# Finding each expert's first 64 tokens over columns that stand for four tokens each

## The diff under test

A product replaces the turning: `vals` is now 1 or 0, and the matmul with `weight` adds four neighbouring tokens with the weights 8, 4, 2, 1. Its 512 columns stay in one PSUM bank, and the copy by ScalarE is gone. `fill_slots` adds to each column that isn't zero a rank that falls with its place, takes the 64 largest of 512 columns, takes rank and code apart into four arrays of single tokens, and takes the 64 largest of those 256 columns. What follows (the two halves side by side) is as before. One constant goes and three come, one of them 512 values spread over all partitions.

```diff
+PACK = 4
+GROUPS = P // PACK
+COLS = NT // 2 * GROUPS
+EMPTY, APART = -float(2 ** PACK // 2), float(2 * 2 ** PACK)
...
                     for p in range(GT // 2):
-                        m = pe.transpose(b_vals[v][:, p * P:(p + 1) * P],
-                                         vals[:, v, 2 * p:2 * p + 2, :].rearrange("p j e -> p (j e)"), k.ident[:, :])
-                    m.then_inc(r_valsT, 1)
+                        q = GT // 2 * g + p
+                        m = pe.matmul(b_code[:, q * GROUPS:(q + 1) * GROUPS],
+                                      vals[:, v, 2 * p:2 * p + 2, :].rearrange("p j e -> p (j e)"), k.weight[:, :],
+                                      start=True, stop=True)
+                    m.then_inc(r_coded, 1)
...
-                g = n - 3
-                if 0 <= g < groups:
-                    act.wait_ge(r_valsT, g + 1)
-                    act.activation(k.found[:, g * 2 * P:(g + 1) * 2 * P], b_vals[g % 2][:, 0:2 * P], ACT.Copy).then_inc(r_found, 1)
...
-                    dve.scalar_tensor_tensor(out=vals[:, v, :, :], in0=marked[:, v, :, :], scalar=TAKEN,
-                                             in1=stretch(k.countdown[:, GT * g:GT * g + GT], E),
-                                             op0=ALU.is_equal, op1=ALU.mult).then_inc(r_vals_s, 1)
+                    dve.tensor_scalar(vals[:, v, :, :], marked[:, v, :, :], TAKEN, None, ALU.is_equal).then_inc(r_vals_s, 1)
...
     def vector(dve):
-        dve.wait_ge(k.r_found, NT // GT)
-        first_of(dve, k.found[:, :], best, s_max, s_rep)
+        coded = bank(2)[:, 0:COLS]
+        dve.wait_ge(k.r_coded, NT // GT)
+        dve.scalar_tensor_tensor(out=filled[:, :], in0=coded, scalar=0.0, in1=k.group_rank[:, :],
+                                 op0=ALU.is_gt, op1=ALU.mult).then_inc(s_unpacked, 1)
+        dve.wait_ge(s_unpacked, 1)
+        dve.scalar_tensor_tensor(out=entry[:, :], in0=coded, scalar=EMPTY, in1=filled[:, :],
+                                 op0=ALU.add, op1=ALU.add).then_inc(s_unpacked, 1)
+        dve.wait_ge(s_unpacked, 2)
+        first_of(dve, entry[:, :], group, s_max0, s_rep0, EMPTY)
+
+        dve.wait_ge(s_max0, rounds)
+        dve.tensor_scalar(round4[:, :], group[:, :], 1.0 / APART, ROUND, ALU.mult, ALU.add).then_inc(s_unpacked, 1)
+        dve.wait_ge(s_unpacked, 3)
+        dve.tensor_scalar(token4[:, :], round4[:, :], ROUND, float(PACK), ALU.subtract, ALU.mult).then_inc(s_unpacked, 1)
+        dve.wait_ge(s_unpacked, 4)
+        dve.scalar_tensor_tensor(out=code[:, 0, :], in0=token4[:, :], scalar=-APART / PACK, in1=group[:, :],
+                                 op0=ALU.mult, op1=ALU.add).then_inc(s_unpacked, 1)
+        dve.tensor_scalar(last4[:, :], token4[:, :], k.half_rank[:, 0:1], None, ALU.add).then_inc(s_unpacked, 1)
+        for n in range(PACK):
+            weight = 2 ** (PACK - 1 - n)
+            dve.wait_ge(s_unpacked, 6 + 3 * n - (n > 0))
+            dve.tensor_scalar(bit[:, n, :], code[:, n, :], EMPTY + weight, None, ALU.is_ge).then_inc(s_unpacked, 1)
+            dve.wait_ge(s_unpacked, 7 + 3 * n)
+            if n < PACK - 1:
+                dve.scalar_tensor_tensor(out=code[:, n + 1, :], in0=bit[:, n, :], scalar=-float(weight), in1=code[:, n, :],
+                                         op0=ALU.mult, op1=ALU.add).then_inc(s_unpacked, 1)
+            dve.scalar_tensor_tensor(out=single[:, n, :], in0=last4[:, :], scalar=-float(n), in1=bit[:, n, :],
+                                     op0=ALU.add, op1=ALU.mult).then_inc(s_unpacked, 1)
+        dve.wait_ge(s_unpacked, 5 + 3 * PACK)
+        first_of(dve, single[:, :, :].rearrange("p n s -> p (n s)"), best, s_max, s_rep)
         dve.wait_ge(s_backc, 1)
         first_of(dve, both[:, :], first[:, 0, :], s_max2, s_rep2)
...
-        "countdown": (T - P * np.arange(NT).reshape(2, NT // 2).T.reshape(1, NT) - p[:, None]).astype(np.float32),
+        "weight": np.where(p[:, None] // PACK == np.arange(GROUPS), 2.0 ** (PACK - 1 - p[:, None] % PACK), 0.0).astype(np.float32),
+        "group_rank": (APART * (COLS - np.arange(COLS))).astype(np.float32),
+        "half_rank": np.where(p < CAP, T // 2, 0)[:, None].astype(np.float32),
```

More of the change, by code:

```diff
@@ L1097, in route @@
         (r_xn, r_xnT, r_xnTc, r_log, r_best_s, r_neg_s,
-         r_marked_s, r_ex_s, r_vals_s, r_chosen_s, r_total_s, r_share_s, r_w, r_valsT, r_found
+         r_marked_s, r_ex_s, r_vals_s, r_chosen_s, r_total_s, r_share_s, r_w, r_coded
          ) = z.sems(
              "r_xn r_xnT r_xnTc r_log r_best_s r_neg_s r_marked_s r_ex_s "
-             "r_vals_s r_chosen_s r_total_s r_share_s r_w r_valsT r_found")
-        b_turn, b_log, b_vals = [bank(0), bank(1)], [bank(5), bank(6)], [bank(2), bank(3)]
-        k.r_found, k.r_xn, k.r_w = r_found, r_xn, r_w
+             "r_vals_s r_chosen_s r_total_s r_share_s r_w r_coded")
+        b_turn, b_log, b_code = [bank(0), bank(1)], [bank(5), bank(6)], bank(2)
+        k.r_coded, k.r_xn, k.r_w = r_coded, r_xn, r_w
         groups = NT // GT
@@ L1163, in step @@
                     pe.wait_ge(r_vals_s, g + 1)
-                    if g >= 2:
-                        pe.wait_ge(r_found, g - 1)
                     for p in range(GT // 2):
-                        m = pe.transpose(b_vals[v][:, p * P:(p + 1) * P],
-                                         vals[:, v, 2 * p:2 * p + 2, :].rearrange("p j e -> p (j e)"), k.ident[:, :])
-                    m.then_inc(r_valsT, 1)
+                        q = GT // 2 * g + p
[3 more added lines that the diff above has]
+                    m.then_inc(r_coded, 1)
             return step
@@ L1227, in step @@
                     if g >= 2:
-                        dve.wait_ge(r_valsT, g - 1)
+                        dve.wait_ge(r_coded, g - 1)
                         dve.wait_ge(r_w, g - 1)
-                    dve.scalar_tensor_tensor(out=vals[:, v, :, :], in0=marked[:, v, :, :], scalar=TAKEN,
-                                             in1=stretch(k.countdown[:, GT * g:GT * g + GT], E),
-                                             op0=ALU.is_equal, op1=ALU.mult).then_inc(r_vals_s, 1)
+                    dve.tensor_scalar(vals[:, v, :, :], marked[:, v, :, :], TAKEN, None, ALU.is_equal).then_inc(r_vals_s, 1)
                     dve.wait_ge(r_ex_s, GT * (g + 1))
@@ L1271, in fill_slots @@
     z = Scope(nc, stack, "right")
+    filled, entry = z.sb("s_filled", [P, COLS]), z.sb("s_entry", [P, COLS])
+    group = z.sb("s_group", [P, CAP])
+    round4, token4 = z.sb("s_round4", [P, CAP]), z.sb("s_token4", [P, CAP])
+    last4, code = z.sb("s_last4", [P, CAP]), z.sb("s_code", [P, PACK, CAP])
+    bit, single = z.sb("s_bit", [P, PACK, CAP]), z.sb("s_single", [P, PACK, CAP])
     best = z.sb("s_best", [P, CAP])
@@ L1277, in fill_slots, with first_of @@
     empty, name = z.sb("s_empty", [P, NP_E]), z.sb("s_name", [P, NP_E])
-    (s_max, s_rep, s_turn, s_turnc, s_back, s_backc, s_max2, s_rep2, s_dup, s_last, s_value_s, s_empty_s,
+    (s_max0, s_rep0, s_unpacked, s_max, s_rep, s_turn, s_turnc, s_back, s_backc, s_max2, s_rep2, s_dup, s_last, s_value_s, s_empty_s,
      s_name_s, s_token, s_move
      ) = z.sems(
-         "s_max s_rep s_turn s_turnc s_back s_backc s_max2 s_rep2 s_dup s_last s_value_s s_empty_s s_name_s "
+         "s_max0 s_rep0 s_unpacked s_max s_rep s_turn s_turnc s_back s_backc s_max2 s_rep2 s_dup s_last s_value_s s_empty_s s_name_s "
          "s_token s_move")
     rounds = CAP // 8
-    def first_of(dve, found, best, max_done, rep_done):
+    def first_of(dve, found, best, max_done, rep_done, gone=0.0):
         for r in range(rounds):
@@ L1292, in first_of @@
                 dve.wait_ge(max_done, r + 1)
-                dve.match_replace(found, best[:, 8 * r:8 * r + 8], found, 0.0).then_inc(rep_done, 1)
+                dve.match_replace(found, best[:, 8 * r:8 * r + 8], found, gone).then_inc(rep_done, 1)
     def sync(sp):
@@ L1302, in sync @@
         sp.wait_ge(k.r_w, NT // GT)
-        sp.wait_ge(k.r_found, NT // GT)
+        sp.wait_ge(k.r_coded, NT // GT)
         sp.wait_ge(k.rows_set, 32 * (NT // GT))
@@ L1611, in program @@
         k.gate = z.sb("gate", [P, KC, E])
-        k.countdown = z.sb("countdown", [P, NT])
+        k.weight, k.group_rank, k.half_rank = z.sb("weight", [P, GROUPS]), z.sb("group_rank", [P, COLS]), z.sb("half_rank", [P, 1])
         k.row_number, k.spare_row, k.second = z.sb("row_number", [P, NP_E]), z.sb("spare_row", [P, NP_E]), z.sb("second", [P, 1])
@@ L1629, in program @@
         k.more_gu, k.more_d = z.sb("e_more_gu", [P, MORE_E, 4, KC, 2 * I]), z.sb("e_more_d", [I, MORE_E, 4, D])
-        k.found = ring.sb("found", [P, T // 2])
         s = fill_slots(nc, ins, k, bank, stack)
@@ L1644, in program @@
             (k.norms[:, :], ins["head_norms"]), (k.kind[:, :], ins["key_kind"]), (k.head_mask1[:, :], ins["head_mask1"]),
-            (k.gate[:, :, :], ins["gate_t"].rearrange("(c p) e -> p c e", p=P)), (k.countdown[:, :], ins["countdown"]),
```

(2 more changed lines are left out.)

## The program it belongs to

```python
w, sel = jax.lax.top_k(probs, K)              # K = 8 of E = 64 experts, for T = 4096 tokens
w = w / jnp.sum(w, axis=-1, keepdims=True)
eid = sel.reshape(-1)
tok = jnp.repeat(jnp.arange(T), K)
oh = jax.nn.one_hot(eid, E, dtype=jnp.int32)
pos = jnp.sum(jnp.cumsum(oh, axis=0) * oh, axis=-1) - 1
valid = pos < CAP                             # CAP = 64 slots
slot = jnp.where(valid, pos, CAP)
xin = jnp.zeros((E, CAP + 1, Hd), x.dtype).at[eid, slot].set(x[tok])
...                                           # the experts, a weighted sum back into the tokens
```

## Baseline

| | |
|---|---|
| median of three runs | 999.8 us (997.22 to 1000.42) |
| the profiled execution, time | 996.73 us |
| the profiled execution, span | 994.7 us |
| busy, share of the span | PE 85%, VectorE 68%, ScalarE 43%, GpSimd 34% |
| VectorE over `found`, eight rounds | 816.79 to 852.07 us of the span |
| second set of rounds and the slot numbers | 853.67 to 860.79 us |
| steady step of the expert stage | 6.72 us for a pair of experts |

### Profiler output for the unedited kernel

One profiled execution on the slowest core, in us unless ns is written; L12 is line 12 of the kernel. 1 busy time (PEld: TensorE's weight loads), 2 busy tenths in 40 slices (PEclk: granted clock), 3 DMA queues, 4 the chain that ended last, 5 costly groups with the idle time before them and its releaser, 6 DMA issues. The chain is left out here.

```text
span 994.7 us, 25976 instructions
## 1 busy us (share of the span) xinstructions
PE 847.8 (85%) x9368; PEld 640.5 (64%) x9368; DVE 672.2 (68%) x1581; ACT 428.0 (43%) x1027; POOL 334.6 (34%) x292
## 2 busy tenths in 40 slices
PE   0799999999999799999889999999998860188882
PEld 0478778778777698889756666666665640055551
DVE  5577877877877665555377777777776479545651
ACT  1244444444444433223456566666666670022330
POOL 1434434434433040000133344433333010257763
PEclk9799999999999999999999999999999985599997
DMA  9300000000001000000001111111110199865542
GB/s 295 100 17 17 13 13 16 14 13 16 14 13 33 2 12 1 0 0 0 3 17 26 27 29 31 32 32 32 32 32 25 41 352 315 211 165 93 93 69 32
DMA packets 62073, 56.60 MB, mean 57 GB/s; under 512 B 24016, under 2 KB 57168, under 8 KB 62032
## 3 DMA queue, kind: packets, MB, share of 16 engines
q1 hardware_dynamic: 55888, 46.61, 16.0%
q0 software_dynamic: 6144, 9.44, 5.6%
HBM read 41.81 MB, written 14.22 MB: 56 GB/s over the span
## 5 line engine op out<-in xcount | busy, mean ns | idle before, releaser
L402 ACT ACTIVATE pr_t<-bank 128x512 f32<-128x512 f32 x128 | 76.4, 597 | 147.7 <-PE bank L300 146.9
L823 POOL TENSOR_TENSOR g_k_bd<-g_k_t,head_mask 128x1024 f32<-128x1024 f32 x32 | 60.6, 1895 | 134.9 <-ACT g_k_t L998 134.9
L300 PE MATMUL bank<-ident,sub 128*128 128x128 f32 x512 | 82.1, 283 | 2.8 <-ACT pr_t L402 2.1
L480 DVE TENSOR_TENSOR sub<-bank,top 128x2048 f32<-128x2048 f32 x32 | 73.3, 2292 | 3.9
L300 PEld LDWEIGHTS bank<-ident,sub 128*128 128x128 f32 x512 | 56.2, 141 | 29.8 <-issue 17.2
L261 POOL TENSOR_TENSOR rot<-part_a,part_b 128x512 f32<-128x512 f32 x32 | 40.9, 1279 | 98.3 <-DVE part_b L489 98.3
L476 DVE TENSOR_REDUCE top<-bank 128x32 f32<-128x2048 f32 x32 | 73.1, 2284 | 0.6 <-PE bank L288 0.4
L647 ACT ACTIVATE f_hid<-bank,b 128x128 f32<-128x128 f32 x128 | 36.6, 368 | 85.6 <-PE bank L593 85.6
L312 PEld LDWEIGHTS bank<-v_bd,pr_t 128*64 128x64 f32 x2048 | 64.9, 138 | 10.8 <-issue 10.8
L818 POOL TENSOR_TENSOR xres<-xres,g_out_bias 128x256 f32 (+1 forms) x32 | 23.4, 730 | 142.7 <-DVE g_xn L1022 142.7
L312 PE MATMUL bank<-v_bd,pr_t 128*64 128x18 f32 x2048 | 71.3, 212 | 0.0
(11 more groups left out here) (203 smaller groups left out, 2005.1 us busy)
## 6 DMA issues: line engine op xcount, KB each, us to landing
e_w_gu<-in_experts_in SPq DMA_DIRECT2D x11, 768.0 KB, 9.3
table<-r_row SPq DMA_DIRECT2D x16, 320.0 KB, 8.4
e_w_d<-in_experts_out SPq DMA_DIRECT2D x11, 384.0 KB, 12.1
xres<-in_x SPq DMA_DIRECT2D x4, 1024.0 KB, 9.5
out<-xres SPq DMA_DIRECT2D x32, 128.0 KB, 1.7
xres<-in_experts_in SPq DMA_DIRECT2D x3, 768.0 KB, 19.1
keys_in<-in_ctx_t SPq DMA_DIRECT2D x32, 64.0 KB, 1.9
vals_in<-in_ctx_t SPq DMA_DIRECT2D x32, 64.0 KB, 1.8
```

The source lines that it names most:

```text
L300: m = pe.transpose(b_pr[:, j * P:(j + 1) * P], sub[:, v, cols], k.ident[:, :])
L402: act.activation(pr_t[:, e, :, :].rearrange("p j q -> p (j q)"), b_pr[:, :], ACT.Exp).then_inc(a_exp, 1)
L480: dve.tensor_tensor(sub[:, u, :].rearrange("p (h s) -> p h s", s=S), sc, stretch(top[:, :], S), ALU.subtract).then_inc(a_sub, 1)
L823: pool.tensor_tensor(k_bd[:, v, :, :, :, :].rearrange("p c b h s -> p (c b) h s"), k_t[:, v, :, :].rearrange("p c (b a s) -> p (c b) a s", ...
```

## Measured

New time over old: 0.9879, so faster.

| | before | after |
|---|---|---|
| median (4 runs each) | 1000.11 us (997.22 to 1002.49) | 986.92 us (985.83 to 992.43) |
| ratio after to before | | 0.9879, 95% interval 0.984 to 0.9918 |
| the profiled execution, time and span | 996.73, 994.7 us | 987.57, 985.8 us |

A forecast was written before the change was run, and what follows sets the result against it. VectorE's rounds over `found`, 35.3 us between routing and the experts, were taken to lie on the path that sets the end. 11.8 + 1.6 - 2.5 = 10.9 us saved gave 989.0 us, range 985.0 to 994.0.

The forecast's parts named there:

- 11.8 us from the search: Slot filling on VectorE, between routing and the experts: shorter searches cut the stage from 35.3 to 23.5 us.
- 1.6 us from routing: Routing: ScalarE loses a 0.40 us copy per group; only some four of eight groups are bound by it.
- 2.5 us given back: First gathers: issued some 13 us earlier, they share transfer engines with weight loads, the first two landing 2 to 3 us later.
- The taking apart: Slot filling: two passes over 512 columns, some 0.7 us each, and 15 small chained operations, 4.7 us in all.
- the halved rate: First gathers: sharing the transfer engines with expert weight loads, they were to run at about half the rate.
- the strongest way to the other side: Gathers get nothing until weights drain near 861 us; time stays about 997 us; chance of landing within 0.3%: 0.05.

## Review

### Why the prediction was right

The main cause of the measured outcome is the shorter search on VectorE, which alone holds the way from routing to the experts. With only that stretch shortened, from 35.34 to 22.83 us, by searching 1248 of the 2048 columns in the kernel before, the kernel took 992.4 us, 0.9891 of before (0.9854 to 0.9927); the full change measured 0.9879 (0.984 to 0.9918).

- The forecast was 989.0 us, in 985.0 to 994.0, as the sum of 11.8 us from the search, 1.6 us from routing and 2.5 us given back; measured were 986.92 us.
- The search, the main term, was forecast to fall from 35.3 to 23.5 us, by passes whose cost is a fixed part and about 1.03 ns for each column. It fell from 35.34 to 23.01 us. The passes came out as interpolated: 0.69 us forecast and measured over 512 columns, 0.42 and 0.43 us over 256. The taking apart cost 4.3 us (1.42 + 2.87) against 4.7 us forecast.
- The Trainium skill, in "VectorE: DVE Perf Modes", section "The TRN2 errata", gives (N + 151) / 0.96 ns for an fp32 tensor_tensor add over N elements. The searches here agree with it, though they are another operation: it gives 691 ns for 512 and 424 ns for 256, and the rows have 0.69 and 0.43 us.
- Routing was to gain 1.6 us from ScalarE's copies, four of the eight at 0.40 us each. The mechanism held, the size did not: it went from 31.27 to 30.33 us, and with the copies alone put back it took 31.16 us. That is the worth of about two copies, not four.
- The give-back at the gathers was mis-sized the most. It was forecast as 2.5 us, from the transfer engines being shared with the queued weight loads at about half the rate; it measured 5.38 us (9.78 against 4.40 us from the first gather's issue to TensorE's first turn of gathered rows). That the queued weight loads cause it is shown: with the loads of five pairs of experts left out, the same early gather needed 4.44 us. The step that failed is the halved rate: the transfer itself grew from 2.86 to 8.24 us, nearly three times.
- The Trainium skill, in "DMA: Bandwidth & Descriptors", section "Queues, rings and completion order", says that each transfer engine takes turns between the queues that have work, a packet at a time. The trace agrees that the gather isn't held until the loads are through: it landed by 858.04 us, with the engines busy for a share of 0.95 still between 860 and 865 us, where the kernel without the five loads, whose first turn comes at 857.80 us, has 0.45. That is why the strongest way to the other side, a gather that gets nothing until the weights have drained, did not happen.

The three terms as the traces measure them, 12.33 + 0.94 - 5.38, give 7.9 us, 3 us less than the 10.9 us forecast; a gain of 7.9 us would still have ended inside the range. The medians differ by 13.2 us. No measured term puts the time on the fast side of the forecast, and the largest error among the terms goes the other way; that the median came out there, and so close to the forecast, is in part luck.

The spread of single executions is as large as the effect, and the traces show where much of it comes from. The code ahead of routing is the same in the eight kernels traced but for the constants loaded, and yet it ends between 783.18 us (the changed kernel's, the earliest of all) and 792.85 us (with ScalarE's copies put back). The later one falls behind by 4.0 us where TensorE's granted clock averages 0.83 over 30 us, and by 2.8 us where it averages 0.86 over 25 us; the changed kernel's execution has 1.00 in both stretches. The last part differs in the same way. After TensorE's first turn of gathered rows the full clock came after 5 us in the kernel before and after 9 us in the changed one, and 4 us more at half the clock are an estimated 2 us. By GpSimd's first scattered sum, 14.1 against 12.8 us after that turn, the changed kernel has lost all of the 1.33 us by which its last part is longer; by the last sum it is still 1.3 us (115.4 against 114.1 us). The kernel before without the five loads, which got the full clock only after 11 us, reached that first sum after 14.8 us, and took 130.24 us from its first turn to the end, against 126.38 us with them; what it lost behind that sum, some 1.9 us, isn't explained by the clock and stays open.

From the end of the second attention on, then, the two traces put the gain at 0.94 + 12.33 - 5.38 - 1.33 = 6.6 us. Against the trace of the kernel before without the five loads, whose gather and medians are those of the kernel before (1001.17 us, ratio 1.0008), it is 10.4 us (213.0 against 202.6 us). The medians put it at 8 to 16 us. How much of the 13.2 us above the 7.9 us of the terms belongs to the change stays open.

### What to carry to other kernels

Where one engine scans a long row many times, cut the row before cutting anything else: four columns in one, plus a cheap second level, took a third off the stage here, and its price could be read from two passes of different length. When a stage becomes shorter, look at what the next one starts with and what is in flight at the new time: here, in the traces, 12.3 us were saved, and 5.4 us went to a gather that now ran among loads it used to follow. Moving such loads later is no cure until it is known what runs there; here the changed kernel with its later loads took 1001.86 us, as long as the kernel before. And before two traces are subtracted, set the same operations side by side in code that the change doesn't touch: here they lay 2.3 to 9.7 us apart before the change was reached.

### What the runs showed of the hardware

A gather and the queued weight loads didn't share the transfer engines evenly: at half the rate 2.86 us would have become 5.7 us. In the three kernels whose gather came early among queued loads (the changed kernel, the kernel before with 1248 columns searched, and the changed kernel with ScalarE's copies put back) it took 8.24, 8.81 and 9.18 us. A scattered sum went from 3.75 us to 10.1 and 10.6 us among weight loads.

TensorE's granted clock came back at different times after its work began, which a single trace can't tell from an effect of the change. Before, the first turn is at 868.32 us; in the changed kernel it is at 858.09 us. Both start at 0.50 of full speed (1.2 GHz) after a stretch in which TensorE had almost nothing to do. Of the kernel before, 1 us a row (length, then PE, weight load, VectorE, ScalarE and GpSimd busy, granted clock as a share of full speed, DMA share, GB/s):

```profile
872.00:873.00 1.00, 1.00 (x7) 0.37 (x5) 0.62 (x2) 0.00 (x0) 0.70 (x2) 0.50 0.63 164
873.00:874.00 1.00, 0.25 (x2) 0.04 (x2) 0.62 (x2) 0.25 (x1) 0.91 (x1) 0.98 0.52 143
```

Of the changed kernel, the same columns:

```profile
866.00:867.00 1.00, 1.00 (x8) 0.62 (x6) 0.00 (x0) 0.00 (x0) 0.00 (x0) 0.50 0.40 126
867.00:868.00 1.00, 1.00 (x9) 0.61 (x6) 0.69 (x1) 0.13 (x1) 0.00 (x0) 0.88 0.18 64
868.00:869.00 1.00, 1.00 (x6) 0.87 (x6) 0.62 (x2) 0.12 (x1) 0.00 (x0) 1.00 1.00 266
```

The full clock (2.4 GHz) is there 5 us after the first turn in the one and 9 us after it in the other; in the six other kernels it took 10 to 11 us. At the lower clock the second pair's turn takes 1.06 us against 0.60 us.
